# High and low halves of q and k stacked by DMA through DRAM instead of by TensorE products

**Profiler page.** How to read it: one execution, slowest core, us unless ns; L and a number is a source line. 1 busy time by engine, 2 the same in 40 slices (tenths; PEclk the granted TensorE clock), 3 DMA queues, 4 the chain that set the end, 5 groups by cost and what they waited for, 6 DMA issues and landing times. The chain is left out here.

```text
span 4263.6 us, 85121 instructions
## 1 busy us (share of the span) xinstructions
PE 3389.8 (80%) x24298; PEld 2771.9 (65%) x24299; DVE 2811.3 (66%) x9877; ACT 2157.3 (51%) x4547; POOL 805.0 (19%) x949
## 2 busy tenths in 40 slices
PE   8888988986611699978888888886888884699991
PEld 6676766765500588856666666664777773488881
DVE  6766767777887544367777777776777756644445
ACT  5666666666500455556666666665433343344440
POOL 0000000002300311010000000001333322555550
PEclk9999999997555799989999999998999975699996
DMA  1000000000100223054444444443000012222227
GB/s 41 15 20 15 20 15 16 20 11 26 57 0 0 101 92 99 30 157 142 147 140 143 141 146 141 146 140 110 11 21 15 19 57 81 76 73 73 74 74 262
DMA packets 265627, 316.29 MB, mean 74 GB/s; under 512 B 20640, under 2 KB 241696, under 8 KB 264992
## 3 DMA queue, kind: packets, MB, share of 16 engines
q1 hardware_dynamic: 237584, 251.24, 18.6%
q0 software_dynamic: 19200, 52.45, 4.0%
q10 hardware_dynamic: 8592, 10.09, 0.7%
HBM read 252.24 MB, written 61.47 MB: 74 GB/s over the span
## 5 line engine op out<-in xcount | busy, mean ns | idle before, releaser
L610 ACT ACTIVATE att_probs<-att_probs,att_negmax 128x256 f32<-128x256 f32 (+1 forms) x2048 | 849.8, 473 | 625.2 <-DVE att_negmax L776 625.0
L537 PE MATMUL att_probsT_ps<-ident,att_probs 128*128 128x128 f32 x3584 | 584.7, 289 | 147.9 <-DVE att_probsT L787 81.5
L537 PEld LDWEIGHTS att_probsT_ps<-ident,att_probs 128*128 128x128 f32 x3584 | 402.2, 144 | 249.2 <-issue 65.8
L1779 DVE TENSOR_TENSOR ffn_hT_low<-ffn_h,ffn_hT_high 128x512 fp32r<-128x512 f32 x256 | 200.8, 788 | 327.9 <-ACT ffn_hT_high L1698 327.9
L1693 ACT ACTIVATE ffn_h<-ffn_h_ps,ffn_b 128x512 f32<-128x512 f32 x256 | 176.4, 689 | 439.1 <-PE ffn_h_ps L1640 438.8
L776 DVE CUSTOM_DVE_ANT_0 att_probs<-att_scores,att_bias 128x256 f32<-128x256 f32 x1024 | 374.5, 420 | 20.7 <-issue 20.5
L1651 PE MATMUL ffn_o_ps<-ffn_w_high,ffn_hT_high 128*128 128x256 f32 x1024 | 298.5, 292 | 84.5 <-DVE ffn_hT_low L1779 69.4
L398 POOL TENSOR_TENSOR att_vareps<-att_meanvar,eps 128x2 f32<-128x2 f32 x64 | 12.3, 192 | 1809.5 <-DVE att_meanvar L697 1809.5
L787 DVE COPY att_probsT<-att_probsT_ps 128x384 f32<-128x384 f32 (+1 forms) x512 | 316.6, 618 | 9.6 <-DVE att_stats L693 7.1
L776 DVE CUSTOM_DVE_ANT_0 att_probs<-att_scores,att_mask 128x128 f32<-128x128 f32 (+1 forms) x1024 | 307.2, 353 | 19.1 <-issue 19.0
L521 PE MATMUL att_scores<-att_k_stacked,att_q_stacked 64*128 64x256 f32 (+1 forms) x2048 | 258.0, 331 | 52.5 <-DVE att_negmax L776 52.3
(11 more groups left out here) (284 smaller groups left out, 8594.1 us busy)
## 6 DMA issues: line engine op xcount, KB each, us to landing
att_bias<-in_fside_Bx16xSxS SPq DMA_DIRECT2D x512, 256.0 KB, 2.8
att_ctx<-in_ctx SPq DMA_DIRECT2D x64, 256.0 KB, 3.0
ffn_raw_w<-in_L_ffn_w SPq DMA_DIRECT2D x16, 1024.0 KB, 6.6
combine_row<-rows_out SPq DMA_DIRECT2D x32, 512.0 KB, 10.9
x_res<-in_x SPq DMA_DIRECT2D x32, 256.0 KB, 2.9
rows_in<-L0rows_z SPq DMA_DIRECT2D x32, 256.0 KB, 2.1
rows_out<-ffn_o SPq DMA_DIRECT2D x16, 512.0 KB, 3.6
x_kept<-x_res SPq DMA_DIRECT2D x32, 256.0 KB, 2.9
```

The lines of the kernel that those rows point to most:

```text
L537: last = pe.transpose(p_t[h % 2][:, to:to + P], probs[:, h % RING, at:at + P], sh.ident[:])
L610: last = act.activation(out, out, ACT.Exp, bias=negmax[:, h % RING, t:t + 1], scale=-1.0)
L1779: dve.tensor_tensor(hT["low"][:, f % HRING, :], h[:, f % 2, :], hT["high"][:, f % HRING, :].bitcast(F32), ALU.subtract).then_inc(h_low, 1)
```

**Timings so far.**

| | us |
|---|---|
| median of 3 runs | 4257.99 (4256.03 to 4259.1) |
| the profiled execution's own time | 4265.31 |
| span of its profile | 4263.6 |
| TensorE busy (matmul) | 3389.8, 80% |
| VectorE busy | 2811.3, 66% |
| ScalarE busy | 2157.3, 51% |

**Computes.**

```python
x = x + _L0_xattn_ref(_layernorm(x), ctx_1024, ...)      # causal mask
x = x + _L0_ffn_ref(_layernorm(x), ...)
x = x + _L1_xattn_ref(_layernorm(x), ctx_1024, fside_Bx16xSxS2_0, ...)   # a bias for each head
x = x + _L1_ffn_ref(_layernorm(x), ...)

# attention
q = split(x_q @ Wq.T)
k = split(x_kv @ Wk.T)
v = split(x_kv @ Wv.T)
scores = einsum('bhqd,bhkd->bhqk', q, k) / math.sqrt(DK) + bias
p = softmax(scores)
o = einsum('bhqk,bhkd->bhqd', p, v)
x = x_q + o @ Wo.T
```

**Patch.** The matrices of zeros and ones, the stacking products and their copies out of PSUM are gone. The halves are stored to a DRAM scratch and loaded again in stacked order, four loads of 32 partitions by 8 KB for each of q and k; the stacked tiles have two buffers, so that a batch's stack is made during the batch before. The other jobs of the two banks move to other slots.

```diff
     causal = layer == 0
     LAG_T, LAG_C, LAG_V = 2, 3, 4
     GROUPS, OCTETS = H // 4, H // 8
-    AT = dict(moments=0, aggregate=1, normalise=2, q2=0, k2=1, q3=2, k3=3, inT=4, back0=5, back1=5, q=6, k=7, v=9,
-              heads=9, q0=11, k0=11, q1=13, k1=13, out=15)
-    ORDER = (["q2", "q3", "yT", "back1", "q", "v", "q0", "q1", "out"],
-             ["k2", "k3", "cT", "back0", "k", "heads", "k0", "k1"])
-    OWN = ("q2", "q3", "k2", "k3")
+    AT = dict(moments=0, aggregate=1, normalise=2, inT=3, q=4, k=5, back0=6, back1=6, v=8, heads=9, out=11)
+    ORDER = (["yT", "q", "back1", "v", "out"], ["cT", "k", "back0", "heads"])
+    STORE_AT, LOAD_AT = dict(q=6, k=7), dict(q=9, k=10)
     LATE = ("out", "heads", "back0", "back1")
     QUAD, OCTET = 4, 8
     COLS = 32
@@ -176,8 +174,8 @@
     RING_T = 2 * QUAD
     STACK = 4 * DK
     PAIR = 2 * DK
-
-    COPIES = {("q", "high"): (0, 2), ("q", "low"): (1, 3), ("k", "high"): (0, 1), ("k", "low"): (2, 3)}
+    HALVES = ("high", "low")
+
     BLOCKS = [(0, 0), (1, 0), (1, 1)] if causal else [(0, 0), (0, 1), (1, 0), (1, 1)]
...
         high = {k: sb(k + "_high", [P, DT, S], F32R) for k in "qk"}
         low = {k: sb(k + "_low", [P, DT, S], F32R) for k in "qk"}
-        stacked = {k: sb(k + "_stacked", [P, H // 2, S], F32R) for k in "qk"}
-
-
-        pick = {kind: sb("pick_%s_%s" % kind, [P, P // PAIR, P], F32R) for kind in COPIES}
+        stacked = {k: [sb(f"{k}_stacked{i}", [P, P // PAIR, DT, S], F32R) for i in range(2)] for k in "qk"}
...
+        halves = {k: nc.dram_tensor(f"att{layer}_{k}_halves", [len(HALVES), PAIR, P // PAIR, DT * S], F32,
+                                    kind="Internal").ap() for k in "qk"}
...
-        picks_zeroed = sem("picks_zeroed")
-        picked = sem("picked")
+        halves_stored = {k: sem(k + "_halves_stored") for k in "qk"}
+        stack_loaded = {k: [sem(f"{k}_stack_loaded{i}") for i in range(2)] for k in "qk"}
...
+                def store_halves(k, n):
+
+                    read(sp, k, n - 1)
+                    if not fixed(n) or n:
+                        sp.wait_ge(scores_done, (n - 1) * H + 1)
+                    for half, src in enumerate((high[k], low[k])):
+                        sp.dma_start(halves[k][half].rearrange("p r c -> r p c"),
+                                     src[:].rearrange("p m s -> p (m s)").bitcast(F32)).then_inc(halves_stored[k], 16)
+
+                def load_stack(k, n, par):
+
+                    sp.wait_ge(halves_stored[k], (n + 1) * (2 * 16))
+                    if not fixed(n) or n >= 2:
+                        sp.wait_ge(scores_done, (n - 1) * H)
+                    for a in range(2):
+                        rows = halves[k][:, a * DK:(a + 1) * DK].rearrange("i d r c -> i d (r c)")
+                        for j in range(2):
+                            to = a * STACK + j * PAIR
+                            src = rows[j:j + 1].broadcast_to([2, DK, P // PAIR * DT * S]) if k == "q" else rows
+                            sp.dma_start(stacked[k][par][to:to + PAIR].rearrange("p r m s -> p (r m s)").bitcast(F32),
+                                         src).then_inc(stack_loaded[k][par], 16)
...
+                for k in "qk":
+                    store_halves(k, 0)
+                for k in "qk":
+                    load_stack(k, 0, 0)
 
                 def one(b, par, inputs=True, ahead=RING):
 
-                    if not causal:
-                        for h in range(H - RING + ahead):
+                    if inputs:
+                        filled(sp, "cT", b - 1)
+                        load_in(b + 2, par)
+                    for h in range(H - RING + ahead):
+                        if not causal:
                             sp.wait_ge(max_done, b * H + h + 1)
                             load_bias(b + (h + RING) // H, (h + RING) % H)
                             if h == 1 and ahead:
                                 store_x(b + 1, 1 - par)
-                    if inputs:
-                        filled(sp, "cT", b - 1)
-                        load_in(b + 2, par)
+                        for k in "qk":
+                            if h == STORE_AT[k] and ahead:
+                                store_halves(k, b + 1)
+                            if h == LOAD_AT[k] and ahead:
+                                load_stack(k, b + 1, 1 - par)
...
-                def stack(k, g, job, b, n):
-
-
-                    bank = 0 if k == "q" else 1
-                    read(pe, k, n)
-                    bank_free(pe, job, b)
-                    for i, pair in enumerate((2 * g, 2 * g + 1)):
-                        m, r = divmod(pair, P // PAIR)
-                        for half, kind in ((high[k], "high"), (low[k], "low")):
-                            last = pe.matmul(p_m[bank][:, i * S:(i + 1) * S], pick[k, kind][:, r, :], half[:, m, :],
-                                             start=kind == "high", stop=kind == "low")
-                    last.then_inc(bank_filled[bank], 1)
...
-                def scores_of_two(b, par, h):
-
-                    if h % 4 == 0:
-                        n = b if h >= 8 else b - 1
-                        read(pe, f"q{h // 4}", n)
-                        read(pe, f"k{h // 4}", n)
+                def scores_of_two(b, half, par, h):
+
+                    if h == 0:
+                        for k in "qk":
+                            pe.wait_ge(stack_loaded[k][par], (half + 1) * (4 * 16))
                     if h >= 2 or not fixed(b) or b:
 
                         pe.wait_ge(max_done, b * H + h)
+                    m, r = divmod(h // 2, P // PAIR)
                     for t in range(QT):
                         at, keys = SPAN[t]
                         for i in range(2):
-                            r = i * STACK
-                            last = pe.matmul(p_s[i][:, at:at + keys], stacked["q"][r:r + STACK, h // 2, t * P:(t + 1) * P],
-                                             stacked["k"][r:r + STACK, h // 2, 0:keys], start=True, stop=True)
+                            rows = slice(i * STACK, (i + 1) * STACK)
+                            last = pe.matmul(p_s[i][:, at:at + keys], stacked["q"][par][rows, r, m, t * P:(t + 1) * P],
+                                             stacked["k"][par][rows, r, m, 0:keys], start=True, stop=True)
...
-                pe.wait_ge(picked, 2 * len(COPIES))
-                for g in range(2):
-                    for k in "qk":
-                        stack(k, g, f"{k}{g}", -1, -1)
...
-                            elif job in OWN:
-                                stack(job[0], int(job[1]), job, b, b - 1)
-                            elif job in ("q0", "q1", "k0", "k1"):
-                                stack(job[0], int(job[1]), job, b, b)
...
                     filled(act, k, b)
+                    if not fixed(b) or b >= 0:
+                        act.wait_ge(halves_stored[k], (b + 1) * (2 * 16))
...
-                def copy_stacked(job, b):
-                    filled(act, job, b)
-                    g = int(job[1])
-                    act.activation(stacked["q"][:, 2 * g:2 * g + 2, :], two_of(0), ACT.Copy).then_inc(bank_read[0], 1)
...
-                def copy_stacked(job, b):
-                    filled(dve, job, b)
-                    g = int(job[1])
-                    dve.tensor_copy(stacked["k"][:, 2 * g:2 * g + 2, :], two_of(1)).then_inc(bank_read[1], 1)
...
-                for kind in COPIES:
-                    dve.memset(pick[kind][:].bitcast(F32), 0.0).then_inc(picks_zeroed, 1)
-                dve.wait_ge(picks_zeroed, len(COPIES))
-                for kind, copies in COPIES.items():
-                    for c in copies:
-                        dve.tensor_copy(pick[kind][:].rearrange("p r (a c d) -> p r a c d", a=2, d=DK)[:, :, :, c, :],
-                                        sh.ident[:].rearrange("p (r a d) -> p r a d", a=2, d=DK)).then_inc(picked, 1)
...
```

More of the change, by code:

```diff
@@ L260, in jobs @@
         def jobs(bank, b):
-            return [j for j in ORDER[bank] if (0 <= b < B if j in OWN else 1 <= b if j in LATE else b < B - 1)]
+            return [j for j in ORDER[bank] if (1 <= b if j in LATE else b < B - 1)]
         def ahead(job, b):
@@ L310, in due @@
         def due(h, first, last):
-            return [job for job, at in AT.items() if at == h and not (first if job in LATE else last and job not in OWN)]
+            return [job for job, at in AT.items() if at == h and not (first if job in LATE else last)]
         def group_at(b, h, first):
@@ L571, in one @@
                         if h < H and h % 2 == 0:
-                            scores_of_two(b, par, h)
+                            scores_of_two(b, half, par, h)
                         if unit := lagged(b, par, h, LAG_T, first, last):
@@ L650, in _ @@
                 copy_v(-1, 0)
-                copy_stacked("q0", -1)
-                copy_stacked("q1", -1)
                 def one(b, half, par, first, last):
```

(6 more changed lines are left out.)

**Effect.** Slower: a run takes 61.9% more time than it did.

The change makes the kernel slower: 6893.09 us (median of 4 runs, 6892.19 to 6895.94) against 4257.82 us, a ratio of 1.6191 with a 95% interval of 1.6163 to 1.6219. From the page of the kernel after: busy time by engine, the slices of the span, and the costliest groups (line, engine, operation, tiles, count | busy us, mean ns | idle us before them and what ended it).

The account below looks back on a forecast made before the run. The prediction took TensorE to set the pace in both attention stages. From 4258 us it took off 243 us for the removed stacking jobs and added 10 us for the two starts: 4025 us, between 3950 and 4120 us.

Parts of the forecast that it names:

- 2 MB of loads a batch: Stack loads in both attentions: 6.8 us at 310 GB/s, some 10 with bias loads; hidden in the first, nearly in the second.
- some 11 us before they were wanted: Stack loads in both attentions: issued at heads 9 and 10, some 11 us before the next batch wants them.
- The rival: Stack loads filling 32 partitions run slowly, TensorE waits 5 us a batch at lower clock: about 4330 us; slower, chance 0.10.
- The gain of TensorE: Eight stacking jobs fewer give 4.5 us a batch; counted 4.2 in the first attention (134 us), 3.4 in the second (109 us).
- The start: Start of each attention: first stacks go through DRAM before anything starts, an estimated 5 us each.

**Why the prediction was wrong.**

The forecast was 4025 us, between 3950 and 4120 us; the kernel took 6893 us.

**The main cause: the transfers were costed as if all 16 DMA engines took part.** The forecast put 2 MB of loads a batch at the 310 GB/s that the busy share of the old traffic implies, 6.8 us, hidden behind the batch before. They take 41.4 us. The loads read [2, 16] rows of 8 KB, and mostly two packets are in flight (38.4 of the 41.4 us), 0.312 us each, at some 51 GB/s; the scores wait 37.9 us for them in each batch of the first attention and 44.4 (887.9 us in 20 waits) in the second. In the whole kernel this wait is 2581.7 us, and the kernel became 2635 us slower. With the same loads cut into pieces of [16] rows, nothing else changed, the kernel took 5248 us instead of 6893; with k's loads alone cut, 6130 us. The Trainium skill, in "DMA: Bandwidth & Descriptors", section "Why a DMA increments its semaphore by 16 and not by 1", says that a DMA runs on the largest number of engines up to 16 that divides the slowest dimension of both its sides: [2, 16] rows into 32 partitions give 2, [4, 32] rows out of 128 give 4. The trace agrees, with two and four packets in flight, and with 16 for the loads cut to [16] rows.

**The second cause: the stores.** The forecast gave them no time of their own on the way to the loads, which it had issued some 11 us before they were wanted. The stores write [4, 32] rows of 2 KB, mostly four packets in flight, and take 13.0 us a batch; k's loads were issued 12 us after k's last store, and q's were issued 8.2 us and k's 2.4 us before the scores wanted them. With the stores cut to [32] rows, beside the cut loads, the kernel took 4956 us, another 292 us less.

**The third cause: where the rows land.** Even on 16 engines, loads into 16 neighbouring partitions move 131 GB/s with the engines over 90% busy, and an 8 KB packet takes 1.01 us; at that rate the 2 MB still take 16 us. Sent to every eighth partition, with size, number and source unchanged, the packets take 0.42 us and the kernel 4595 instead of 4956 us (the results are then computed from misplaced rows). The Trainium skill, in "SBUF — State Buffer", section "Door 1: The DMA port swizzle", says that DMA bandwidth depends on how many of 16 ports the partitions reach; by its table 16 neighbours reach 4 ports and 16 rows eight apart reach 8. The runs agree in direction; at the page's 27.2 GB/s a port, an estimate for 4 ports is 109 GB/s. 131 was measured, over loads in a row that go to other partitions each time, and the measurement decides.

**The rival was named, but priced at about an eighth.** The forecast's other side was that loads into 32 partitions might run far below the full rate and cost 5 us a batch, with TensorE at the lower clock behind each wait, 4330 us in all. The wait was 38 to 44 us. What it named, few partitions, was a part of it (361 us came back when the rows were spread); the number of packets in flight was the larger part (1645 us came back when the loads alone were cut). The granted clock did fall, to 0.66 from 160 to 960 us against 0.97 before, but a batch without its wait took 30.9 us, about as long as the 31.0 us of a batch with no such transfers at all. The chance of 0.10 and the upper bound of 4120 us rested on a rate read from transfers of another shape, with 128 partitions outermost.

**The gain of TensorE was over-counted: for the stacking products taken away, 4.2 us a batch were forecast in the first attention and 3.4 in the second.** With no stores and loads of the stacks after the first two batches, but the jobs in their new slots, steady batches take 31.0 and 34.0 us against 31.2 and 34.8 before (the forecast read 32.0 from three batches of the first): 0.2 and 0.8 us. With the jobs moved back to the old slots it is 29.0 and 31.0 us, 2.2 and 3.8 us gained. So removing the products is worth what the forecast said in the second attention and half of it in the first, and the new slots take most of it back: 154 us between the two kernels, 4426 and 4272 us, which differ in nothing but the slots and the order of the jobs. In the first attention, with the old slots, the removal lowers TensorE's busy time from 27.8 to 24.3 us a batch, 3.5 us where the forecast counted 4.5 for the products, and its idle time grows from 3.4 to 4.7 us; why it grows stays open. With the new slots the same instructions keep TensorE busy for 26.0 us a batch instead of 24.3, and for 28.7 instead of 26.3 us in the second attention (by the busy share of windows of 400 us), at a granted clock of 0.90 against 0.94 and of 0.90 against 0.99. The traces show where: with a batch of the first attention cut in eighths from its copy of cT on, the clock of the new slots is full in the second to the fifth, then 0.91, 0.80 and 0.66, and 0.76 in the first of the next, and TensorE is busy for 60 to 72% of the last three. With the old slots it is full in the first six and 0.78 and 0.79 in the last two. So the new slots, which leave TensorE little to do from head 12 to head 2, go with the lower clock there; no run tried that by itself.

**The start was forecast at 5 us in each attention, since the first stacks go through DRAM before anything begins.** In the kernel without later transfers (4426 us) the first two batches wait 95.1 us for their stacks in the first attention, and 193.8 us in both together: the same slow loads.

**The sum closes.** Kernel time less the score products' wait for the stacks, by the profiles' totals: 6893 - 2582 = 4311 us after the change, 5248 - 995 = 4253 with the loads cut, 6130 - 1848 = 4282 with k's loads alone cut, 4956 - 699 = 4257 with the stores cut too, 4595 - 377 = 4218 with the rows spread, 4426 - 194 = 4232 with no later transfers. All lie within 2.2% of each other and within 1.3% of the kernel before, so the wait is the slowdown, to within some 55 us; and 4272 - 195 = 4077 us with the old slots is what is left of the forecast gain.

**What to carry to other kernels.**

Before a transfer is costed by a rate, look at the outermost dimension of both its sides and at the partitions that it lands in: a leading dimension of 2, such as a broadcast or a pair of halves, put 2 MB on two engines and made 40 us of what was costed at 7. A low busy share of the DMA engines while a consumer waits for a load (here 10 to 19% beside a wait of 38 us) was the sign of it in the profile. And when work is taken from an engine, test its removal apart from any new order of the rest: the new order took back 2.0 of 2.2 us a batch that the removal gave here in the first attention, and 3.0 of 3.8 in the second.

**What the runs showed of the hardware that was not expected.**

- 8 KB packets take 0.312 us with two in flight and 1.01 us with 16 in flight into 16 neighbouring partitions. Into every eighth partition they take 0.42 us, and those that start with 16 in flight take no longer (0.41 us).
- Issuing such a load of 128 KB took SyncE 0.44 us (3.54 us for eight) with neighbouring partitions and 0.62 us (4.95 us for eight) with every eighth.
- Slow loads and stores hold up others on the queue. The bias loads of 256 KB, which share it, took 2.8 us to land before and 9.4 us after (medians). On average, over the 384 to 448 of 512 whose landing the traces tell, they took 2.9 us before, 10.7 after, 8.9 with the stacks' loads cut, 5.6 with the stores cut too, and 3.4 with the rows at every eighth partition.
